# Expert weights loaded over their low halves in place of a staging ring, and the first block's work in another order

## The diff under test

The raw weights of every expert are loaded into the memory of their own low halves (`w_raw` lies where `w_lo` lies), and the subtraction is done in place. The ring is gone, and with it the wait of each load for an earlier split; the loads are issued one behind the other. The first block's `x` goes to the freed staging memory (`x_first`), so that the second block's `x` is loaded early. The small inputs are loaded ahead of the weights. In the first block, sigmoid, `u` and its part of B u follow each of the three convolution groups, the last two gate projections are cut in halves and put between scan steps, and the residual on GpSimd waits for `u`. The splits stand in other places: experts 0 to 5 up to the first block's output, 6 to 8 ahead of the routing, and 9 to 15 on VectorE one in each of the first seven expert steps.

```diff
         w_hi = sb("w_hi", [P, KC, E, 3, H], F32R)
+        first_use = ExitStack()
+        w_raw = alloc(first_use)("w_raw", [P, KC, E, 3, H])
+        first_use.close()
         w_lo = sb("w_lo", [P, KC, E, 3, H], F32R)
         wst = sb("wst", [P, 2, KC, 3, H])
...
-        w_staged = [wst[:, 0], wst[:, 1], w_third]
+        x_first = w_stage[:, 0:TT * C].rearrange("p (t c) -> p t c", c=C)
...
+        W_SIZES = (2, 2, 2, 3, 3, 4)
+        W_GROUP = [g for g, n in enumerate(W_SIZES) for e in range(n)]
+        w_in_sem = [sem(f"w_in{n}") for n in range(len(W_SIZES))]
...
+        LATE_SPLIT = 9
...
-        THIRDS = 6
-        W_STAGE = [e % 3 if e < THIRDS else e % 2 for e in range(E)]
-
-        def w_user(e):
-            return max([n for n in range(e) if W_STAGE[n] == W_STAGE[e]] + [-1])
 
         def w_arrived(eng, e):
-            eng.wait_ge(w_in_sem[W_STAGE[e]], 16 * 3 * (W_STAGE[:e].count(W_STAGE[e]) + 1))
+            eng.wait_ge(w_in_sem[W_GROUP[e]], 16 * 3 * W_SIZES[W_GROUP[e]])
...
                 def load_w(e0, e1):
 
                     for e in range(e0, e1):
-                        wait(sp, w_lo_ready, w_user(e) + 1)
                         for t, proj in enumerate((q_proj, k_proj, v_proj)):
-                            sp.dma_start(w_staged[W_STAGE[e]][:, :, t], proj[e].rearrange("(k p) h -> p k h", p=P)
-                                         ).then_inc(w_in_sem[W_STAGE[e]], 16)
+                            sp.dma_start(w_raw[:, :, e, t], proj[e].rearrange("(k p) h -> p k h", p=P)
+                                         ).then_inc(w_in_sem[W_GROUP[e]], 16)
...
                 def x_load(i, p):
 
-                    sp.wait_ge(r_ready, upto(i, p, 1, 0))
+                    if i:
+                        sp.wait_ge(r_ready, upto(i, p, 1, 0))
+                    else:
+                        sp.wait_ge(x_in, 16)
                     sp.dma_start(xt, xv[:, tiles(i, p, 0, TT), :]).then_inc(x_in, 16)
...
                 load_w(0, 3)
...
-                load_w(3, 4)
                 x_load(0, 1)
-                load_w(4, E)
+                load_w(3, E)
                 x2_store(0, 0)
...
-                pool.wait_ge(dve_const, WIN_LO)
                 pool.wait_ge(mod_ready, 1)
+                pool.wait_ge(u_ready, FI)
                 residual(0, 0)
...
+                act.dma_start(x_first, tok_view(x)[:, 0:TT, :]).then_inc(x_in, 16)
...
-                act.wait_ge(params_in, 16 * N_PARAMS)
-                hidden(0, 0)
...
-                split_w(0, 1)
+                act.wait_ge(params_in, 16 * N_PARAMS)
+                hidden(0, 0)
+                split_w(0, 2)
 
                 act.wait_ge(mod_mm, 4)
                 nc.scalar.mul(data[:, :, 0:TAPS - 1], ident[:, 0:FI * (TAPS - 1)].rearrange(
                     "p (f j) -> p f j", f=FI), 0.0)
-                for f in range(FI):
-                    evacuate_projection(f, f + 1, 0, 0)
-                    pow_copy(3 + f)
-                act.wait_ge(ht_lo_ready, 1)
-                for f in range(FI):
+
+                def first_sigmoid(f):
+
+                    if f == 0:
+                        act.wait_ge(ht_lo_ready, 1)
                     act.wait_ge(conv_ready, f + 1)
                     nc.scalar.activation(sg[:, f], cv[:, f], ACT.Sigmoid).then_inc(csig_ready, 1)
+
+                evacuate_projection(0, 1, 0, 0)
+                pow_copy(3)
+                evacuate_projection(1, 2, 0, 0)
+                first_sigmoid(0)
+                pow_copy(4)
+                evacuate_projection(2, 3, 0, 0)
+                first_sigmoid(1)
+                pow_copy(5)
+                first_sigmoid(2)
                 act.wait_ge(mod_ready, 1)
-                evacuate_projection(FI, 2 * FI, 0, 0)
-                split_w(1, 2)
+                evacuate_projection(3, 4, 0, 0)
+                split_w(2, 5)
                 for k in range(3 + FI, SCAN):
                     pow_copy(k)
-                split_w(2, 4)
+                    split_w(k - 1, k)
+                evacuate_projection(4, 5, 0, 0)
+                split_w(8, 9)
+                evacuate_projection(5, 6, 0, 0)
...
+                split_w(9, 10)
                 hidden(0, 1)
-                split_w(4, 5)
+                split_w(10, E)
                 data_out(0, 1)
-                split_w(5, 7)
-                act.wait_ge(w_lo_ready, THIRDS)
                 row_squares(0, 0)
                 x_parts(0, 0)
                 gates_out(0, 1)
-                split_w(7, 9)
                 conv_sigmoid(0, 1)
-                split_w(9, E)
                 exp(0, 0)
...
-                        tt(w_lo[:, :, e], w_staged[W_STAGE[e]], w_hi[:, :, e].bitcast(F32), ALU.subtract
+                        tt(w_lo[:, :, e], w_raw[:, :, e], w_hi[:, :, e].bitcast(F32), ALU.subtract
...
+                split_w(0, 1)
+
+                def first_u(f):
+
+                    dve.wait_ge(csig_ready, f + 1)
+                    tt(sg[:, f], sg[:, f], cv[:, f], ALU.mult).then_inc(u_ready, 1)
+
                 first_conv(0)
                 dve.wait_ge(late_in, 16 * N_LATE)
                 tt(sim_sq[:], simt, simt, ALU.mult).then_inc(dve_const, 1)
                 first_conv(1)
-                split_w(0, 1)
+                first_u(0)
                 first_conv(2)
-                for f in range(FI):
-                    dve.wait_ge(csig_ready, f + 1)
-                    tt(sg[:, f], sg[:, f], cv[:, f], ALU.mult).then_inc(u_ready, 1)
+                first_u(1)
+                first_u(2)
                 norm_piece(0, 0, 1)
+                split_w(1, 2)
+                take_input(0, 0, BU_BANK0)
+                scan_step(0, 0, 0)
+                split_w(2, 3)
+                scan_step(1, 0, 0)
+                dve.wait_ge(r_ready, 1)
+                dve.wait_ge(mv_ready, 3)
+                modulate(hb, xt, 0, 1, 0, 2)
+                scan_step(2, 0, 0)
+                link.done(modulate(hb, xt, 0, 1, 2, 4))
+                scan_step(3, 0, 0)
+                link.wait()
+                dve.wait_ge(rs_ready, 3)
+                shift(hb, 0, 0, 0, 2)
+                scan_step(4, 0, 0)
+                link.done(shift(hb, 0, 0, 2, 4))
+                scan_step(5, 0, 0)
+                link.wait()
+                for t in range(TT // 2):
+                    nc.vector.bn_stats(bst[:, 1, t], hb[:, t])
+                scan_step(6, 0, 0)
+                for t in range(TT // 2, TT):
+                    ins = nc.vector.bn_stats(bst[:, 1, t], hb[:, t])
+                link.done(ins)
+                scan_step(7, 0, 0)
+                link.wait()
+                apart(dve)
+                for t in range(TT):
+                    ins = nc.vector.bn_aggr(mv[:, 1, t], bst[:, 1, t])
+                ins.then_inc(mv_ready, 1)
+                split_w(3, 4)
+                scan_step(8, 0, 0)
                 dve.wait_ge(colnorm_mm, 1)
                 ts(col_inv[:], ps[:, QK_BANK, 2 * P:2 * P + E], 1e-24, None, ALU.max).then_inc(dve_const, 1)
                 dve.wait_ge(act_const, CM_HI)
                 third = slice(2 * CM_ROW, 2 * CM_ROW + S)
                 tt(cm_parts[third, :], cm_ld[third, :], cm_parts[third, :].bitcast(F32), ALU.subtract
                    ).then_inc(dve_const, 1)
-                take_input(0, 0, BU_BANK0)
-                dve.wait_ge(r_ready, 1)
-                dve.wait_ge(mv_ready, 3)
-                scan_step(0, 0, 0)
-                modulate(hb, xt, 0, 1, 0, 2)
-                scan_step(1, 0, 0)
-                link.done(modulate(hb, xt, 0, 1, 2, 4))
-                scan_step(2, 0, 0)
-                link.wait()
-                dve.wait_ge(rs_ready, 3)
-                shift(hb, 0, 0, 0, 2)
-                scan_step(3, 0, 0)
-                link.done(shift(hb, 0, 0, 2, 4))
-                scan_step(4, 0, 0)
-                split_w(1, 2)
-                scan_step(5, 0, 0)
-                link.wait()
-                stats(hb, 1, link).then_inc(mv_ready, 1)
-                scan_step(6, 0, 0)
-                dve.wait_ge(mod_ready, 1)
-                tt(wout[:], wout[:], modv[:, 2:3, :].to_broadcast([P, FI, C]), ALU.mult).then_inc(dve_const, 1)
-                scan_step(7, 0, 0)
-                dve.wait_ge(col_inv_ready, 1)
-                for k in range(KC):
-                    ins = tt(sn[:, k], simt[:, k], col_inv[:], ALU.mult)
-                ins.then_inc(dve_const, 1)
-                scan_step(8, 0, 0)
                 norm_piece(4, 0, 1)
                 dve.wait_ge(st_hi_ready, 1)
                 low = slice(CM_ROW, CM_ROW + S)
                 tt(st_parts[low, :], ps[0:S, ST_BANK0, :], st_parts[0:S, :].bitcast(F32), ALU.subtract
                    ).then_inc(s_parts_ready, 1)
-                split_w(2, 3)
+                dve.wait_ge(mod_ready, 1)
+                tt(wout[:], wout[:], modv[:, 2:3, :].to_broadcast([P, FI, C]), ALU.mult).then_inc(dve_const, 1)
+                split_w(4, 5)
```

(63 more changed lines are left out.)

## The computation

```python
# x: 4096 tokens x 256; S = 16 states; 384 inner channels; 16 experts of 256 x 128
h = layernorm(x) * (1 + ca) + sa                      # ca, sa, ga, ...: silu(c) @ wmod
proj = (layernorm(h) * ln_w + ln_b) @ W_in            # 256 -> 768
data, gate = proj[..., :384], proj[..., 384:]
u = silu(sum(shifted(data, j) * conv_w[:, j] for j in range(3)))
Bu = u @ Bm.T                                         # 384 -> 16
states = scan(lambda s, b: s @ (eye(16) + A.T) + b, Bu)
x = x + ga * (h + (sigmoid(gate) * (states @ Cm.T)) @ W_out)
h = layernorm(x) * (1 + cb) + sb
logits = unit_rows(h) @ unit_columns(sim) - sigmoid(gates)
w = softmax(where(relu(logits) > 0, relu(logits), -inf))  # two best experts where none is active
q, k, v = (einsum('nc,ech,ne->nh', h, p, w) for p in (q_proj, k_proj, v_proj))
o = softmax(q @ k.T / sqrt(128)) @ v                  # all 4096 tokens as one sequence
x = x + gb * einsum('ne,nh,ehc->nc', w, o, o_proj)
```

## Baseline

| what | value |
|---|---|
| median of three runs | 1455.74 us |
| profiled execution, its time and its span | 1453.88 us, 1452.1 us |
| busy over the span: PE, DVE, ACT, POOL | 95%, 80%, 47%, 49% |
| 80 to 100 us: PE busy, DVE busy, granted clock | 14.9 us, 13.0 us, 0.83 |
| 100 to 120 us: PE busy, DVE busy, granted clock | 2.0 us, 13.0 us, 0.56 |
| 120 to 140 us: PE busy, DVE busy, granted clock | 20.0 us, 15.9 us, 0.93 |
| 180 to 400 us: PE busy, DVE busy, granted clock | 215.6 us, 165.1 us, 1.00 |

### Its profile

How to read it: one execution, slowest core, us unless ns; L and a number is a source line. 1 busy time by engine, 2 the same in 40 slices (tenths; PEclk the granted TensorE clock), 3 DMA queues, 4 the chain that set the end, 5 groups by cost and what they waited for, 6 DMA issues and landing times. The chain is left out here.

```text
span 1452.1 us, 21064 instructions
## 1 busy us (share of the span) xinstructions
PE 1377.4 (95%) x6988; PEld 1217.9 (84%) x6988; DVE 1155.1 (80%) x2188; ACT 676.0 (47%) x1347; POOL 712.8 (49%) x637
## 2 busy tenths in 40 slices
PE   5857989999999999999999999999999999999998
PEld 4757889999999999999999967878787887878876
DVE  7668487686875868767677888999999999989766
ACT  4340221302213013130011088888888888888983
POOL 3331131311312213112014166888888888989997
PEclk9788999999999999999999999999999999999999
DMA  4130110010100111010115450010000100000000
GB/s 132 54 113 15 31 39 27 26 39 30 39 28 26 39 31 39 17 36 19 57 50 193 141 195 16 8 37 8 18 27 15 30 16 29 15 26 12 16 15 30
DMA packets 83133, 62.96 MB, mean 43 GB/s; under 512 B 13984, under 2 KB 75856, under 8 KB 82768
## 3 DMA queue, kind: packets, MB, share of 16 engines
q1 hardware_dynamic: 55408, 46.46, 10.1%
q10 hardware_dynamic: 27616, 15.15, 3.5%
HBM read 36.55 MB, written 25.03 MB: 42 GB/s over the span
## 5 line engine op out<-in xcount | busy, mean ns | idle before, releaser
L1648 PE MATMUL ps<-w_hi,memory_r 128*128 128x384 f32 x2048 | 570.7, 343 | 23.5 <-DVE wst L1376 19.7
L1379 DVE SCALAR_TENSOR_TENSOR wst<-ps,w_cur,wst 128x384 f32<-128x384 f32 x480 | 295.4, 615 | 167.4 <-PE ps L1648 154.0
L1648 PEld LDWEIGHTS ps<-w_hi,memory_r 128*128 128x128 f32 x2048 | 376.5, 189 | 28.0 <-DVE wst L1376 19.9
L1869 POOL TENSOR_TENSOR memory_rest<-memory_rest,pf 128x512 f32<-128x512 f32 x248 | 348.9, 1407 | 65.3 <-ACT pf L1976 55.9
L1648 PE MATMUL ps<-w_lo,memory_r 128*128 128x384 f32 x1024 | 344.7, 337 | 0.0
L2042 DVE TENSOR_TENSOR p_lo<-pf,p_hi 128x512 fp32r<-128x512 f32 x256 | 276.6, 1081 | 38.6 <-ACT p_hi L1978 38.1
L1648 PEld LDWEIGHTS ps<-w_lo,memory_r 128*128 128x128 f32 x1024 | 194.2, 190 | 4.7 <-issue 1.4
L1976 ACT ACTIVATE pf<-ps 128x512 f32<-128x512 f32 x256 | 153.1, 598 | 74.0 <-PE ps L2148 54.6
L1936 ACT COPY ps<-shift_rows 128x512 f32<-128x512 f32 x254 | 151.7, 597 | 5.8
L1978 ACT ACTIVATE p_hi<-ps 128x512 fp32r<-128x512 f32 x256 | 152.0, 594 | 0.0
L2023 DVE TENSOR_REDUCE mx<-ps 128x1 f32<-128x512 f32 x224 | 147.7, 679 | 1.2 <-PE ps L2137 1.2
(11 more groups left out here) (240 smaller groups left out, 2121.0 us busy)
## 6 DMA issues: line engine op xcount, KB each, us to landing
qk_scratch<-wst ACTq DMA_DIRECT2D x56, 128.0 KB, 2.2
memory<-in_x SPq DMA_DIRECT2D x8, 512.0 KB, 4.1
x_scratch<-memory SPq DMA_DIRECT2D x8, 512.0 KB, 2.9
o_scratch<-memory_rest SPq DMA_DIRECT2D x16, 256.0 KB, 3.3
x2b<-x_scratch SPq DMA_DIRECT2D x32, 128.0 KB, 2.2
out_x<-memory_rest SPq DMA_DIRECT2D x32, 128.0 KB, 1.7
v_scratch<-wst ACTq DMA_DIRECT2D x60, 64.0 KB, 1.8
memory_r<-qk_scratch SPq DMA_DIRECT2D x9, 256.0 KB, 4.8
```

Of the source, the lines that this page charges most:

```text
L1379: nc.vector.scalar_tensor_tensor(out=dst, in0=src, scalar=w, in1=dst, op0=ALU.mult, op1=ALU.add).then_inc(moe_acc, 1)
L1648: ins = nc.tensor.matmul(ps[:, s % MOE_BANKS, 0:H3], x_part[p][:, k, rows], w_part[:, k, e].rearrange("p t h -> p (t h)"), start=(k == 0 a ...
L1869: nc.gpsimd.tensor_tensor(p_sum[:, p], p_sum[:, p], pf[:, j % PB], ALU.add).then_inc(p_summed, 1)
```

## Measured

The kernel now needs 1.6% less time.

The kernel after takes 1433.36 us (median of four runs, 1430.26 to 1435.87) against 1455.28 us before (the median of four runs, the three of the first table among them): 21.9 us less, a ratio of 0.9843 with a 95% interval of 0.9825 to 0.9862. It lies inside the forecast range, 2.4 us from the forecast 1431 us.

A forecast was written before the change was run, and what follows sets the result against it. The prediction took TensorE to bound the kernel nearly everywhere, but the weight ring at the start of the expert stage; 22.5 (ring) + 3 (first block) - 3 (late splits) + 2 (clock) = 24.5 us, hence 1431 us, range 1424 to 1438 us.

The forecast's parts named there:

- The main cause: Start of the expert stage: without the ring no load waits for a split, and TensorE goes on 22.5 us sooner.
- The first block ends earlier: First block: convolution about 1.5 us instead of 3.98, B u starting near 32.5 us, about 3 us arriving at the logits.
- the 1 to 2 us that were set for it: First block's scan: the gate projections put into it give back 1 to 2 us of the earlier gain.
- the routing was taken at its old 7.7 us: Ahead of the expert steps: routing from 83.7 to 91.4 us had nothing earlier moved, as long as before.
- the fifth expert step at 92.5 us: TensorE, after four steps and 5.5 us of B u, goes on near 95.5 us, had nothing earlier moved, instead of 118.0.
- The splits in the expert steps: First expert steps: seven splits of 0.9 us, with VectorE nearly as full as TensorE, take back 3 us.
- The clock: TensorE's clock, granted 0.56 between 100 and 120 us: less time at the low level adds 2 us, an estimate.
- The strongest way to the other side: Projections stretch every scan step and seven late splits starve TensorE, eating the whole gain and leaving 1460 us.

## Review

### Why the prediction was right, and the steps in it that failed

**The main cause holds in kind.** The prediction said that TensorE's 19.74 us wait ahead of the expert steps comes from the three-place ring, whose loads wait for splits, and that nearly the whole gain would be this wait. Before, VectorE had its last splits one by one behind ScalarE's roundings and those behind the transfers, up to 109.65 us; after, all transfers are issued by 36 us, the routing begins at 80.95 us, and the wait is 1.38 us. With the ring taken away and all else left in its old order, the kernel took 1442.05 us against 1457.3 us, 15.3 us less, where the whole change made 21.9 us. The kernel before was timed anew beside it and came out 2 us slower than beside the kernel after; as shares the two gains are 1.0% and 1.6%. By the traces, at the second tile of the expert steps, it is 9.8 of 18.5 us. So the main cause of the shorter time is that no load waits for a split any more; its exact share stays open. The rest is the new order of work. With the ring gone alone VectorE was through with the second block's convolution near 84.1 us and after near 77.4 us: it had done the first block's last step before it 4.4 us sooner, two splits (1.7 us) no longer stood ahead of it, and no GpSimd instruction lay in it (4.19 us in place of 6.29 us), while 1.46 us went back to a wait for ScalarE. At one and the same number of splits ahead of the routing, ten, the new order took 1436.52 us and the old one 1442.05 us timed side by side, 5.5 us less.

**The first block ends earlier, as said.** The forecast was B u at 32.5 us and the logits about 3 us sooner. B u began at 32.52 us (before 36.59 us) and the logits at 78.24 us (before 80.93 us), 2.7 us sooner. The first convolution fell from 3.98 us to 1.54 us once the residual on GpSimd no longer ran beside it. The gate projections, with one split more, stretched the scan by little: from the copy of its input to its last step it took 13.1 us before (43.36 to 56.46 us) and 15.0 us after (38.02 to 53.02 us), 1.9 us, within the 1 to 2 us that were set for it.

**The main step that failed: the routing was taken at its old 7.7 us.** It took 13.5 us. Its instructions do not take that long; GpSimd's do. Before, GpSimd's multiplication for u and most of the second block's residual fell beside the splits, where two splits took 6.07 us, and the time was hidden in the ring. After, the routing has moved up to meet them. With the residual cut to one column in 256, the two instructions that had stood beside it fell from 2.42 and 2.14 us to 0.18 and 0.23 us, and the routing to 8.5 us, of which 2.6 us are still the multiplication for u. In the kernel with the ring gone alone, where GpSimd was through before it, the routing took 5.8 us (99.82 to 105.64 us). So 5.8 us is its own length, 7.7 us was already a blocked one (one instruction of 2.11 us beside a GpSimd add), and 13.5 us holds 7.7 us of blocking. The Trainium skill, SBUF — State Buffer, Who interferes with whom, says that VectorE and GpSimd share a pair of SBUF ports as an exclusive lock, that whoever issues first has it for its whole instruction while the other stands, that a VectorE instruction with two SBUF inputs contends with a GpSimd instruction that reads SBUF, as one in a two-port mode does with GpSimd, and that a reduction never contends on this chip. The routing's rows agree: the ends coincide within 0.1 us, and the reduction at 87.67 us passed in 0.22 us beside a GpSimd instruction that ran from 87.62 to 89.98 us. With ten splits in a row GpSimd stood longer than one instruction, through seven whole splits, and there the measurement decides.

**Where the miss went.** By the forecast TensorE would go on with the fifth expert step at 92.5 us, behind B u. B u ended at 93.75 us, as the first expert step had waited 1.38 us for the low half of x, which GpSimd had finished late beside the three splits (4.07 us in place of 2.5 us). The longer routing ended at 94.45 us, and TensorE went on at 95.12 us: 2.6 us late, and 22.9 us sooner than before in place of 25.5 us. So most of the 5.8 us that the routing took beyond its 7.7 us were hidden behind B u. They came out again in the expert steps, which VectorE entered late and with seven splits more to do, as TensorE's 4.04 us wait. With the residual cut TensorE went on at 93.97 us, 1.15 us earlier, but VectorE began its accumulations at 90.19 us, 4.3 us earlier, and the second tile began 5.7 us earlier; by the medians of the two kernels, which were not timed side by side and whose runs overlap, it was 2.8 us.

**The splits in the expert steps were sized a little low.** They were set at 3 us, and measured 4.3 us. The two kernels whose first tile ran at a granted clock of 1.00 show it: the 16 steps took 22.8 us with the splits in them (the residual cut) and 18.5 us with the splits put ahead of the routing. VectorE was busy for 21.2 us of the 22.7 us. The kernel after took 24.2 us, and the kernel before 19.8 us, with a low stretch of the clock in each. Putting them ahead of the routing gained nothing either, 1436.52 us against 1433.36 us with overlapping intervals, since ten splits in a row then kept GpSimd's subtraction for the low half of x standing, and TensorE waited 5.97 us for it.

**The clock did not give back 2 us.** The prediction added them for less time at the low level after a shorter wait. The two rows show the first tile in each kernel, before and after: start and end, length, then busy time (with the number of instructions) of PE, PEld (TensorE's loading of weights), DVE, ACT and POOL, and the granted clock, third from the end.

```profile
117.40:137.10 19.70, 19.06 (x105) 18.85 (x106) 15.50 (x41) 0.00 (x0) 1.22 (x2) 0.86 0.00 1
...
94.40:118.60 24.20, 19.43 (x105) 18.81 (x106) 21.19 (x49) 0.00 (x0) 1.22 (x2) 0.86 0.00 1
```

The mean is 0.86 in both. Before, TensorE came out of its 19.74 us wait at 0.50, the 1.2 GHz level, and worked at it from 118.04 to about 122.8 us. After, it stood 4.04 us in the first steps for VectorE from 97.83 us on, the granted clock was 0.50 from 100 us, and TensorE worked at that level from 101.87 to about 106.5 us. So the low stretch in which the tile's steps ran was as long as before, 4.6 us against 4.8 us, and nothing came back there. With the residual cut this wait was 1.08 us, and the clock 1.00 from 100 to 120 us.

**The sum.** Said: 22.5 + 3 - 3 + 2 = 24.5 us. On the traces it is 22.9 us at the first accumulation, less 4.4 us in the first tile, and 19.2 us in the span. By the medians it is 21.9 us, because the profiled execution of before was 1.4 us under its median and that of after 1.3 us over its own. The forecast was 2.6 us too high by the medians and 5.3 us by the spans. At the second tile, by the traces, it missed by 6.0 us: 2.6 us in TensorE's restart, and 3.4 us in the first tile, which had been set at 1 us more (3 us for splits less 2 us for the clock) and took 4.4 us more. The kernel with the residual cut, whose second tile came 5.7 us earlier, shows that nearly all of it hangs on GpSimd's residual beside the routing, with the wait and the low clock that follow in the first steps. That the median came within 2.4 us of the forecast time is in part luck: single runs of either kernel lie 5.6 us apart (1453.96 to 1459.62 us, 1430.26 to 1435.87 us).

**The strongest way to the other side**, scan steps stretched by projections and late splits starving TensorE until the gain is gone, was real in kind and small in size: 1.9 us in the scan and 4.4 us in the first tile. The loads landing at once cost nothing that the trace shows: no engine waited for a weight transfer, though a q_proj transfer took 3.3 us from issue to landing in place of 2.2 us (medians).

### What to carry to other kernels

A ring whose places are freed by the engine that also carries the critical path can turn its transfers into waits on that path, here for ten splits and 19.74 us of TensorE; where the result of the split has its own memory, the raw data can be loaded there and the ring dropped. When work is moved up, look at what GpSimd does in the new place: durations of VectorE instructions read from a stretch in which GpSimd rested do not hold beside its long two-input instructions. Work put into the steps of a pipeline costs at least what the second-busiest engine has no room for. Here VectorE was busy for 15.5 us of 18.4 us without the seven splits, which add 6.1 us: 3.2 us too much by that sum, an estimate, and 4.3 us measured in the length of the steps.

### What the runs showed of the hardware

The blocking between VectorE and GpSimd goes both ways. A row of VectorE instructions can keep GpSimd out to its end: a GpSimd subtraction of 128x1024 took 2.5 us with VectorE's splits out of the way, 4.07 us beside the last of three splits, and 8.60 us beside ten in a row; both times it ended 2.2 us behind the last split. But a row does not always do so. With the ring gone alone a GpSimd multiplication that started at 85.73 us came in between the second and the third of ten splits and took 2.92 us, and it was VectorE that stood: three splits took 9.75 us, and all ten 15.83 us and not 8.77 us. What decides who gets in is not shown. An instruction of VectorE that reads one input from PSUM, `lg<-ps,inv_norm`, passed in 0.21 us at 85.56 us within the 8.60 us of GpSimd's. And a VectorE instruction of 0.2 us can take 2.8 us in this way, so a chain of small instructions pays most: 7.7 us on top of a routing of 5.8 us.
